# Routing three batches during the fourth, and running 18 full expert tiles ahead of the other 24

**Profiler page.** How to read it: one execution, slowest core, us unless ns; L and a number is a source line. 1 busy time by engine, 2 the same in 40 slices (tenths; PEclk the granted TensorE clock), 3 DMA queues, 4 the chain that set the end, 5 groups by cost and what they waited for, 6 DMA issues and landing times. The chain is left out here.

```text
span 903.1 us, 18204 instructions
## 1 busy us (share of the span) xinstructions
PE 812.8 (90%) x6272; PEld 657.9 (73%) x6272; DVE 534.8 (59%) x1564; ACT 409.3 (45%) x1156; POOL 375.9 (42%) x460
## 2 busy tenths in 40 slices
PE   4899999999999999999999999883579999999992
PEld 3667777887777797777787777672568877788882
DVE  1677777666777665777675676645814444344441
ACT  1357767516777714777641766620013322222320
POOL 1046566304665503576420534501524444455542
PEclk8899999999999999999999999995559999999997
DMA  9503333112343203334201000005754566633334
GB/s 225 175 16 126 130 106 118 60 62 94 118 132 110 100 1 132 106 110 137 84 35 51 2 1 2 2 1 190 279 174 94 152 167 184 187 60 59 60 42 117
DMA packets 57327, 90.34 MB, mean 100 GB/s; under 512 B 5974, under 2 KB 27080, under 8 KB 57192
## 3 DMA queue, kind: packets, MB, share of 16 engines
q1 hardware_dynamic: 49176, 78.16, 26.1%
q0 software_dynamic: 8064, 11.02, 7.3%
HBM read 53.11 MB, written 37.68 MB: 101 GB/s over the span
## 5 line engine op out<-in xcount | busy, mean ns | idle before, releaser
L415 POOL TENSOR_TENSOR prob<-prob,share 128x549 f32<-128x549 f32 (+4 forms) x288 | 187.1, 684 | 178.4 <-DVE share L959 178.4
L746 ACT ACTIVATE prob<-prob,low 128x549 f32<-128x549 f32 (+4 forms) x320 | 168.8, 530 | 101.9 <-DVE low L953 101.9
L953 DVE CUSTOM_DVE_ANT_0 prob<-work,mask 128x552 f32<-128x552 f32 (+4 forms) x320 | 134.4, 458 | 42.0 <-PE work L551 41.8
L1272 POOL DMA_INDIRECT ysum<-yb,row x42 | 66.5, 1584 | 109.8 <-DMA ysum<-yb,row 77.8
L611 PE MATMUL y_text<-shared,v_mem 128*64 128x512 f32 (+4 forms) x640 | 101.0, 427 | 1.0 <-DVE shared L984 0.9
L423 POOL TENSOR_TENSOR shared<-shared,es_hi 128x512 fp32r<-128x512 f32 x48 | 52.3, 1111 | 80.8 <-ACT es_hi L777 80.8
L488 PE MATMUL work<-xhi,weights_a 128*128 128x276 f32 x256 | 78.4, 306 | 7.0 <-DVE low L953 6.4
L727 ACT ACTIVATE qk_hi<-work 128x552 fp32r<-128x552 f32 x64 | 40.4, 632 | 86.2 <-PE work L490 86.2
L582 PE MATMUL turned<-ident,prob 128*128 128x128 f32 x448 | 72.2, 292 | 5.8 <-POOL prob L415 5.8
L490 PE MATMUL work<-xhi,weights_b 128*128 128x276 f32 x256 | 75.0, 293 | 0.0
L489 PE MATMUL work<-xlo,weights_a 128*128 128x276 f32 x256 | 74.9, 293 | 0.0
(11 more groups left out here) (203 smaller groups left out, 2022.9 us busy)
## 6 DMA issues: line engine op xcount, KB each, us to landing
ring<-wsplit SPq DMA_DIRECT2D x16, 1536.0 KB, 9.9
wsplit<-es_hi SPq DMA_DIRECT2D x48, 256.0 KB, 2.7
wsplit<-shared SPq DMA_DIRECT2D x48, 256.0 KB, 3.2
shared<-_L_ffn_kernel_gating_EDF SPq DMA_DIRECT2D x16, 256.0 KB, 2.7
shared<-in_L_ffn_kernel_up_EDF SPq DMA_DIRECT2D x16, 256.0 KB, 2.8
shared<-in_L_ffn_kernel_down_EFD SPq DMA_DIRECT2D x16, 256.0 KB, 2.9
out<-ysum SPq DMA_DIRECT2D x1, 2196.0 KB, 8.9
acc<-in_txt SPq DMA_DIRECT2D x4, 512.0 KB, 9.1
```

The source lines that it names most:

```text
L415: nc.gpsimd.tensor_tensor(rows, rows, share[0:SIZE[i], p % 2, i, h:h + 1].to_broadcast([SIZE[i], SEEN[i]]), ALU.mult).then_inc(norm_done, 1)
L746: nc.scalar.activation(rows, rows, ACT.Exp, scale=-1.0, bias=low[0:SIZE[i], p % 2, i, h:h + 1], accum_out=total[0:SIZE[i], p % 2, i, h:h + ...
L953: nc.vector.tensor_tensor_reduce(dst, src, m, 1.0, 3.0e38, ALU.add, ALU.min, low[rows, p % 2, i, h:h + 1]).then_inc(unit_free, 1)
```

**Timings so far.**

| | before |
|---|---|
| median of 3 runs | 903.7 us (902.88 to 906.13) |
| profiled execution: time, span | 904.82 us, 903.1 us |
| TensorE, VectorE, ScalarE, GpSimd busy | 812.8, 534.8, 409.3, 375.9 us |
| 60 to 660 us: TensorE, VectorE, GpSimd busy | 555.8, 405.6, 257.6 us |
| 620 to 640 us: TensorE busy, granted clock | 1.4 us, 0.50 |
| 640 to 672 us: TensorE busy, granted clock | 22.7 us, 0.50 |
| 718 to 731 us: DMA share, rate | 0.87, 270 GB/s |
| 800 to 850 us: TensorE busy, DMA rate, granted clock | 50.0 us, 59 GB/s, 1.00 |
| TensorE's wait for the first weights / for the shifted images | 7.1 / 4.7 us |

**Task.**

```python
h = concatenate([tokens_of(x), txt], axis=1)                  # (4, 549, 256)
h = h + attn(layernorm(h), w_q, w_k, w_v, w_o)                # causal, 16 heads of 64
x = layernorm(h)
probs = softmax(einsum('BTD,DE->BTE', x, router))             # E = 8
weights, indices = top_k(probs, 2)
norm_weights = softmax(weights)
full_weights = sum(one_hot(indices) * norm_weights[..., None], axis=2)
gating = einsum('BTD,EDF->BTEF', x, gate)                     # F = 512
fuse = silu(gating) * einsum('BTD,EDF->BTEF', x, up)
down = einsum('BTEF,EFD->BTED', fuse, w_down)
h = h + einsum('BTED,BTE->BTD', down, full_weights)
```

**Patch.** The number of tiles stays 42. The kernel makes two tables of rows:

- `PRE` = 18 tiles hold only full groups of 128 slots out of the first three batches, experts upwards. Their ranking is cut into eight steps of VectorE, one behind each pair of heads of the fourth batch (`pre_step`). Counting and mapping are TensorE units of the first block (`C`, `M`), the mapping between two row tiles of the output projection. The first four gathers are issued in the first block.
- `POST` = 24 tiles hold the rest. Their routing is cut into steps of VectorE behind the tiles 0 to 11 (`post_step`), with small units of TensorE, ScalarE and GpSimd between the tiles. They run over the experts downwards, so that experts 7 to 4 are still in the ring and 3 to 0 are loaded once more.

Twelve experts' loads stand in place of eight, two of them issued in the first block. The tables and the ring are moved in SBUF to make room. At the start the copy of the images shifted by half a patch, made by an SBUF-to-SBUF DMA before, is loaded from memory directly, the first text load goes ahead of the K weights, and the second pair of images is done between the K and V weights.

```diff
-NTILE = (2 * NTOK + E * (SLOT - 1)) // SLOT
+NPRE = (B - 1) * NT
+PRE = -(-(2 * (B - 1) * T - E * (SLOT - 1)) // SLOT)
+POST = (2 * NTOK - PRE * SLOT + E * (SLOT - 1)) // SLOT
+NTILE = PRE + POST
...
@@ SyncE, first block @@
-                                sp.dma_start(
-                                    px[ch * P:(ch + 1) * P, g, 64 * side + 1:64 * side + T0, :].rearrange(
-                                        "y (r q) d -> y r (q d)", r=G),
-                                    x[2 * g + side, ch].rearrange("(r y) w -> y r w", y=P)).then_inc(px_in[g], 16)
-                    def shift_images(g):
...
-                        sp.dma_start(flat[KP:2 * KP, 0:COLS * P - DX], flat[0:KP, DX:COLS * P]).then_inc(px_shifted[g], 16)
+                                for half in range(2):
+                                    sp.dma_start(into[:, :, 0:IMG - half * DX],
+                                                 rows[:, :, half * DX:IMG]).then_inc(px_in[g], 16)
...
-                    for b in range(PIECES // BATCH_PIECES - 1, B):
-                        store_batch(b)
+                    store_batch(B - 2)
                     for k in range(2):
                         sp.wait_ge(es_out[k], 16 * PIECES)
+                    sp.wait_ge(unit_ready, frames[B].is_ready(("K", NPAIR - 1)))
+                    load_expert(sp, ring, 0)
+                    sp.wait_ge(unit_ready, frames[B].is_ready(("M", 0)))
+                    sp.wait_ge(we_in, 32)
+                    sp.sem_inc(we_ready, 1)
+                    load_expert(sp, ring, 1)
+                    store_batch(B - 1)
...
@@ GpSimd, first block, last batch @@
+                            pool.wait_ge(row_made, 1)
+                            for t in range(NHEAD):
+                                gather(nc.gpsimd, t)
...
@@ VectorE, first block, the steps p = 1 and 6, 7 of eight @@
+                    def pre_step(fr, p):
...
+                        elif p == 1:
+                            dve.wait_ge(consts, NCONST)
+                            dve.wait_ge(valid_made, 2)
+                            dve.wait_ge(exp_given, 1)
+                            pre.scale()
+                            pre.top(1)
+                            pre.pick(0)
+                            pre.drop()
...
+                        else:
+                            k = p - 6
+                            nc.vector.tensor_tensor(lane_hot_a[k], slot_f[:, 1, k, :].unsqueeze(2).to_broadcast([128, NPRE, SLOT]),
+                                                    lanes.unsqueeze(1).to_broadcast([128, NPRE, SLOT]), ALU.is_equal
+                                                    ).then_inc(hot_made, 1)
@@ VectorE, first block, behind each pair of the last batch @@
+                            if last:
+                                pre_step(fr, p)
...
+        def load_expert(sp, ring, e):
...
+            s = e % NRING
+            for h in range(2):
+                sp.dma_start(ring[h][:, s * WE:(s + 1) * WE].bitcast(F32).rearrange("p (k n) -> p k n", k=NPIECE),
+                             wsplit[h, e].rearrange("k p n -> p k n")).then_inc(we_in, 16)
...
@@ SyncE, second block @@
-                    for e in range(E):
+                    landed(2)
+                    for e in range(2, E):
                         if e >= NRING:
                             if e == NRING:
                                 sp.wait_ge(tables, 1)
-                            end = sp.value_load(after_i[0:1, e - NRING:e - NRING + 1], min_val=0, max_val=NTILE)
+                            end = sp.value_load(end_i[0:1, e - NRING:e - NRING + 1], min_val=0, max_val=PRE)
                             sp.wait_ge(down_ready, end + 1)
...
+                        load_expert(sp, ring, e)
+                        landed(e + 1)
+                    sp.wait_ge(tables, 2)
+                    for e in reversed(range(NRING)):
+                        end = sp.value_load(end_i[0:1, E + NRING + e:E + NRING + e + 1], min_val=PRE, max_val=NTILE)
+                        sp.wait_ge(down_ready, end + 1)
+                        load_expert(sp, ring, e)
+                        landed(E + NRING - e)
...
@@ GpSimd, second block @@
+                    def loads(k):
...
+                        for a, of in enumerate((idf, weigh[:, k, :])):
+                            nc.gpsimd.tensor_tensor(load[:, n, a, :], tile_hot[:, n, :],
+                                                    of.unsqueeze(2).to_broadcast([128, ND, POST]), ALU.mult).then_inc(load_made, 1)
...
                     for t in range(NTILE):
                         scatter(t)
                         if t + NG < NTILE:
-                            gather(t + NG)
+                            if t + NG == PRE:
+                                pool.wait_ge(row_made, 2)
+                            pool.wait_ge(xt_ready, t + 1)
+                            gather(nc.gpsimd, t + NG)
+                        if t in (8, 9):
+                            loads(t - 8)
...
@@ TensorE, second block, in the loop over the tiles @@
+                        if t == 3:
+                            count_post()
+                        if t in (10, 11):
+                            map_post(t - 10)
...
@@ VectorE, second block, in the loop over the tiles @@
                         lower_f(t)
+                        post_step(t)
```

More of the change, by code:

```diff
@@ L141, in batch_units @@
             units += [("L", b - 1)]
+        if p == 4 and last:
+            units += [("C", 0)]
         units += [("S", p, i) for i in DOWNWARD]
@@ L144, in batch_units @@
         units += STARTED + VALUES[:EARLY]
-    units += [("O", i) for i in range(NT)]
+    units += [("O", i) for i in range(2)] + ([("M", 0)] if last else []) + [("O", i) for i in range(2, NT)]
     return units + ([] if last else VALUES[EARLY:]) + ENDED + ([("L", b)] if last else [])
@@ L163, in fusion_block_kernel, with room @@
         logit = keep("logit", [128, ND, E])
+        ring_at = []
+        ring = []
+        for h in range(2):
+            ring_at.append(nc.sbuf_base)
+            ring.append(keep(f"ring{h}", [128, NRING * WE], F32R))
+        xg = keep("xg", [128, NG, C])
+        row = keep("row", [128, NTILE], I32)
+        share2 = keep("share2", [128, NTILE])
+        expert_i = keep("expert_i", [1, NTILE], I32)
+        end_i = keep("end_i", [1, 2 * E], I32)
+        spare = acc[:, 0:(B - 1) * (NT - 1), :].rearrange("p a c -> p (a c)")
+        spare_at = [0]
+        def room(n):
+            spare_at[0] += n
+            return spare[:, spare_at[0] - n:spare_at[0]]
+        tri, ones, lanes, tiles = room(128), room(128), room(SLOT), room(NTILE)
+        valid, ids, idf, full_at = (room(ND) for _ in range(4))
+        ahead, lane_of, count, taken = room(E), room(1), room(E), room(E)
+        lower_e, higher_e = (room(E * E).rearrange("p (a e) -> p a e", a=E) for _ in range(2))
+        one_hot = room(2 * ND * E).rearrange("p (k n e) -> p k n e", k=2, n=ND)
+        rank = room(ND * E).rearrange("p (n e) -> p n e", n=ND)
+        weigh = room(2 * ND).rearrange("p (k n) -> p k n", k=2)
+        slot_f = room(4 * NPRE).rearrange("p (a k n) -> p a k n", a=2, k=2)
+        chosen_a = room(NPRE * E).rearrange("p (n e) -> p n e", n=NPRE)
+        tile_hot_a = room(2 * NPRE * PRE).rearrange("p (k n t) -> p k n t", k=2, n=NPRE)
+        load_a = room(4 * NPRE * PRE).rearrange("p (k n a t) -> p k n a t", k=2, n=NPRE, a=2)
         wsplit = nc.dram_tensor("wsplit", (2, E, NPIECE, 128, 512), F32)
@@ L230, in fusion_block_kernel @@
             COLS = 64 + T0
-            px = shared[0:2 * KP, 0:2 * COLS * P].rearrange(
-                "p (g s d) -> p g s d", g=2, d=P)
+            px = [t.rearrange("p (s d) -> p s d", d=P) for t in
+                  (shared[0:2 * KP, 0:COLS * P], v_mem[0:2 * KP, DX * C:DX * C + COLS * P])]
             w_in = [sem(f"w_in{m}") for m in range(3)]
             px_in = [sem(f"px_in{g}") for g in range(2)]
-            px_shifted = [sem(f"px_shifted{g}") for g in range(2)]
             wr_in = sem("wr_in")
@@ new lines, in loads @@
+                    def loads():
+                        pool.wait_ge(tile_hot_made, 1)
+                        pool.wait_ge(weigh_made, 2)
+                        for k in range(2):
+                            for a, of in enumerate((idf[:, 0:NPRE], weigh[:, k, 0:NPRE])):
+                                nc.gpsimd.tensor_tensor(load_a[:, k, :, a, :], tile_hot_a[:, k, :, :],
+                                                        of.unsqueeze(2).to_broadcast([128, NPRE, PRE]),
+                                                        ALU.mult).then_inc(load_made, 1)
@@ L437, in body @@
                                 rstd_of(norm_no(b, 0))
+                            if p == 0 and last:
+                                make_tables()
                         if last:
+                            loads()
                             rstd_of(norm_no(b, 1, last), 0, NT - 1)
```

(102 more changed lines are left out.)

511 lines of the change are left out of this document (339 added, 172 removed).

**Predicted.** The end was taken as set first by an empty stretch, then by the tiles: 903.7 - 42.5 + 8 + 27 + 2 - 3 = 895, put at 892 us because early loads also meet tiles with free buffers; range 872 to 906.

**After the run.** Slower: a run takes 1.7% more time than it did.

The changed kernel took 919.4 us (median of 4 runs, 914.95 to 924.42) against 903.3 us (the kernel before, now four runs): a ratio of 1.0174, 95% interval 1.0116 to 1.0231. It is slower. The profiled execution took 920.12 us, its span is 918.1 us against 903.1 us.

What follows compares the result with a forecast made beforehand.

Steps and rivals of the forecast that it cites:

- The empty stretch: Between the last logits and the first tile's transposes: tiles start right after the switch of blocks, 42.5 us less.
- The mapping: TensorE's products turning ranks into rows, in the output projection and among the tiles: the sum had no term for them.
- the second routing's work on GpSimd and VectorE between the tiles: Between the tiles of the second block: this work was to add some 2 us.
- The fourth batch's routing steps: Seven VectorE steps of some 2 to 4 us behind the fourth batch's pairs: TensorE delayed by about 8 us.
- The weight loads: Expert loads among the tiles: about five more meeting tiles, an estimated 5.4 us each, 27 us added.
- The start: At the kernel's start: 3 us may be won of the 4.7 us TensorE awaited the shifted images.
- The strongest way to slower: Six added loads cost 42 us, steps delay tiles and pairs 12 and 10 us: 922 us; slower by over 0.5%: 0.12.

**Why the prediction was wrong.**

It said 892 us, 11 us faster; measured were 919.4 us, 16 us slower.

- **The empty stretch: right.** 42.5 us less were forecast between the end of attention and the first tile, by starting the tiles straight after the switch of blocks. The profiles show 52.3 us before and 9.9 us after, 42.5 us less.
- **The mapping: the step that failed, and the main cause.** The sum gave "some 2 us" to the second routing's work on GpSimd and VectorE between the tiles and nothing at all to TensorE's mapping, that is, to the 70 narrow matrix products that turn ranks into rows. They had stood in a stretch where TensorE had nothing else to do, beneath the making of their own tables; with nearly all of them left out, the kernel before took 898.4 us instead of 903.3, only 4.9 us less. The change put them into streams that TensorE fills. With nearly all of them left out, the changed kernel took 897.7 us instead of 919.4, 21.7 us less. Without mapping the two kernels are thus equal, and the mapping's new place accounts for the 16.1 us between them. It is not the only cost: without mapping the won stretch is used up by the others, 14.0 us in the fourth batch's pairs and 20.0 us among the tiles (227.0 us, against 207.1 us in the kernel before without its mapping), of which 5.4 us are a wait for the mapping's table.
- **What makes the mapping dear there.** Its own time comes first: 60 instructions in the output projection took 9.84 us, and 80 in the tile loop 13.4 us (two instructions are one product). Then the clock: it fell to 0.50 (1.2 GHz) during the unit in the projection, although TensorE was busy throughout, and 3.8 us of the next products ran at that level; with the products of this unit spread among wide ones the clock stayed at 1.00 there, and from the first row tile's addition to the third's it took 12.3 us instead of 17.1 (5.5 us in the kernel before). The Trainium skill (TensorE: Matmul & The Clock Gate, section What's actually happening) has two levels of that clock and the lower one for an idle engine. This trace agrees on the levels, but not on what went before: TensorE was busy for 3.00 of the 3.00 us in which the clock fell. Among the tiles a wait did go before. Last, a wait: GpSimd multiplied the second table behind an addition to `ysum` that came 8.4 us after the one before, while weights were loaded; TensorE stood idle for 3.35 us, and the mapping behind it ran at half the clock. With only that table made ahead of the addition, the unit ran at a clock of 0.99 in 4.64 us instead of 8.74 us, tile 11 took 11.9 us instead of 20.2, and the kernel 910.7 us, 8.7 us less.
- **The fourth batch's routing steps: too small.** 8 us were forecast for the delay by VectorE's steps behind the pairs of heads. The pairs 2 to 7 took 14.0 us more (93.3 us instead of 79.3), and TensorE waited 7.1 us there for VectorE's copies. The size is firm: the first five of these pairs took the same to 0.11 us in five profiles with the steps, the last 12.8 to 14.2 us. Which share is VectorE's steps and which GpSimd's work for the same routing, for which TensorE waited 3.6 us, no run isolated.
- **The weight loads: too large, by a wrong reading.** 27 us more were forecast, from 5.4 us a load: the additions to `ysum` followed each other every 4.58 us without a load, so the 21.7 us above that pace over all tiles were put down to four loads. But 4.58 us was the pace at which GpSimd's late additions caught up with the tiles: from tile 21 to 34 they came from 11.5 us behind to 6.5 us. The tiles themselves take 4.87 us, and above that the kernel before lost 10.9 us, or 2.7 us a load; the changed kernel lost 18.2 us in its tiles under loads, 7.3 us more. With the second load of four experts left out, their tiles, which had lost 10.9 us of these 18.2, lost nothing, and the kernel took 912.1 us, 7.3 us less; that both differences are 7.3 us is chance, the second is uncertain by some 6 us. The additions do slow down under a load, to some 8.5 us from one to the next. By the Trainium skill (DMA: Bandwidth & Descriptors, section Queues, rings and completion order) each DMA engine serves the queues that have work in turn. The trace agrees in kind: it shows the slower additions where the weights' queue is at work, but no queue by itself.
- **The start: the number about right, the way wrong.** 3 us less were forecast out of the 4.7 us for which TensorE had awaited the shifted images. The profiles show that wait replaced by one of 5.2 us for the token weights; the products on the images start at 15.57 us instead of 15.39. What went were TensorE's waits for VectorE's split weights behind them (3.0 and 1.2 us before, 0.4 and 0.2 us after), and at the first batch's pairs the changed kernel is 4.1 us ahead, at the store of the third batch's rows 1.9 us. That the number is near 3 is luck.
- **How the misses add up.** The loads were put 20 us too high, and this hid more than half of what the mapping was put too low: with 7.3 us in place of 27 the sum would have said 875 us, 44 us under the measured time. In the profiles the mapping's places make up 33.0 us of these (11.6 us in the projection, 21.4 us in tiles 11 and 12), the routing steps' pairs some 6 us.
- **The strongest way to slower, 922 us,** came out near the time by the wrong terms, so by luck: 42 us for added loads that cost 7.3 us, 22 us for routing steps at pairs and tiles that cost some 17 us, and no mapping.

**What to carry to other kernels.**

Work that moves out of an empty stretch has to be priced anew for the engine that receives it: what cost 4.9 us beneath other work cost 21.7 us in a stream that was full, through its own time, a lower clock and a wait for its inputs. To find whose the loss is, take the same work out of both kernels and compare; that two such kernels come out equal can still be a balance of other terms. And an interval between two events of a chain that lags is its catching-up pace; the period is read at the engine that sets it.

**What the runs showed of the hardware.**

- TensorE's granted clock fell from 1.00 to 0.50 within 9.84 us of full work, when that work was products of 128x128 weights with 36 columns each. With four such products behind every three of 256 columns it stayed at 1.00 over 9.5 us. In tile 11 of the same run, behind a wait of 4.93 us, the clock was at 0.50 and stayed there from 712 to 740 us, with five such products (48 columns) behind every three wide ones and TensorE busy all the time.
- A narrow fp32 instruction with 128x128 weights and 48 columns took about 0.116 us at full clock (4.64 us for 40) and 0.218 us at half clock (8.74 us for 40). With the 84 columns of the kernel before it took the same at half clock, 0.217 us (17.33 us for 80).
- Two profiles of unchanged attention work, the fourth batch of the kernel before with and without its later mapping, differ by 4.7 us (132.6 and 137.3 us). The difference lies ahead of the first pair's end (2.9 us) and behind the last pair (1.5 us); the intervals between the pairs agree to 0.23 us. What a change does to the pairs can be read from single profiles, a few us around them can't.
